# Another order for batch 0's front in a gated recurrence and MLP kernel: copies, exponentials, pieces and additions moved

## The chip, the cores and the metric

The kernel runs on one core of one Trainium2 chip. The metric is the device time of one execution in microseconds (us). Of three runs the median is 1902.07 us (1901.59 to 1902.87).

## The reference

Input is x of 4 batches x 1024 tokens x 1024 channels, a context of the same shape, two gates, a decay and a bonus per channel, and two weight matrices (4096 x 1024 and 1024 x 4096) with biases. What is computed:

```python
x = x + tanh(g_xattn) * wkv(w, u, layernorm(x), ctx)   # a scan over the tokens, per channel
X = layernorm(x).astype(float16)
D = gelu(X @ W0.T + bias0).astype(float16)             # exact gelu, 4096 wide
E = (D @ W1.T + bias1).astype(float16)
x = x + tanh(g_ffn) * E
```

wkv keeps a numerator p and a denominator q per channel; with k the normalised input and v the context, y = (p + e^(u+k) v) / (q + e^(u+k)), and p and q decay by e^w per token. The weights stay float32 in the reference; the kernel scales them by 1024 and splits each into a high and a low float16 part, so each product is two matmuls.

## The kernel before, in words

Each engine has its own program; they are tied by semaphores, and the order on each engine is written out by hand.

**Recurrence.** Tokens are along the free axis and channels on the partitions. A *unit* is one block of 128 channels (8 blocks) times a stretch of tokens of a batch. In batch 0 there are 24 units: 0 to 7 over tokens 0 to 255, 8 to 15 over 256 to 511, 16 to 23 over 512 to 1023. Per unit PE transposes normalised x into a PSUM bank of `front` (L1080), ACT takes the exponential (`exps`, L683), DVE does a product, two scans, two sums and a reciprocal (`unit`, L926 to L943), and POOL multiplies (L557) and adds the result to x in `X2` (`residual`, L561), saves the state (L576) and seeds a later unit's scans (`seed`, L540). In batch 0 x comes in as tiles T of 128 tokens: DVE takes moments (`stats_x`, L820 to L834), POOL the power -1/2 (`rstd_of`, L547), DVE the offset (`offset_x`, L851), ACT normalises (`norm_x`, L668), DVE adds a ramp (`lessen_x`, L860, reads the row `grow`, which comes by the DMA of `wrow` and ACT's Relu, L660). PE's transposes of a unit need all its tiles.

**Second layernorm.** After the additions, for each tile T of tokens PE transposes X2 to tokens (`tokens_x2`, L1101), DVE takes moments and an offset (L878), ACT or DVE normalises to float16 (`norm_x2`, L690 or L886), PE transposes back (`channels_x2`, L1119) and ACT copies it into XT (`copy_xt`, L699). The copies of tiles 0 and 1 come before PE's first early group, 2 and 3 before slot 25, 4 to 7 before slot 64.

**Projection.** A *group* is 16 matmuls (8 blocks x high and low part) into one of three banks of `accs`; ACT drains it with a gelu into DT. Batch 0 starts with 64 early groups of 256 columns (L1144, `gelu_early`, L740): slots K = 0 to 24 over the first quarter of the tokens, then both quarters mixed. Slots from 64 on have 512 columns (L1163, and L1185 for the second matrix). At slot 22 (`SECOND`) tiles 2 and 3 go through the second layernorm and tiles 4 to 7 of x are normalised; at 61 (`THIRD`) tiles 4 to 7 go through the second layernorm.

**Pieces.** A piece is one of the 32 blocks of the first matrix. SP loads it into a ring of five rows (`load_piece`, L365); ACT makes the high part (L730) and scales the row (L732), POOL subtracts (L588, `lo_piece`), SP stores both parts to `parts_dram` for later batches (L375). A group of block nb waits for lo_done > nb. Pieces 0 to 11 are prepared ahead of slot 0 (`WITH_UNIT`, `BEHIND`), 12 to 31 at the slots of `PREP_SLOT`. A load waits for the low part of the piece that had its ring row, and is issued three slots after that one's slot.

**Slots.** All engines run the same loop over slots. `UNIT_SLOT` says at which slot PE and ACT do a unit's transposes and exponentials, `ADD_SLOT` at which slot POOL's addition stands in its order. Within a slot ACT does: exponentials, copies, norm_x, norm_x2, the group's gelu, then its piece. POOL does: rstd, additions, then the low part. ACT needs a table load (1.28 us) whenever it changes between gelu and exponential. Engines wait for each other only through semaphores, so a slot has no fixed time.

Names that the change touches: `place_front` and `PREP_SLOT`, `channel_bank` and `channels_x2`, the first loads of SP, the order of POOL's, ACT's and DVE's lists ahead of slot 0 and at slots 22 and 25, and `keys`.

Of the kernel before, what the change touches and what calls it, by code (L numbers as in the profile page):

```python
# [9 lines left out]
F16 = mybir.dt.float16  # L10
# [53 lines left out]


def place_front():
    for i, (k, a) in enumerate(((1, 4), (1, 7), (1, 9), (1, 11), (7, 14), (7, 16), (12, 18), (12, 21))):
        UNIT_SLOT[CB + i], ADD_SLOT[CB + i] = k, a
    for i, (k, a) in enumerate(((31, 35), (32, 40), (36, 44), (40, 48), (45, 53), (49, 56), (52, 58), (56, 60))):
        UNIT_SLOT[2 * CB + i], ADD_SLOT[2 * CB + i] = k, a  # L70
    at = EXTRA
    for i, k in enumerate((43, 46, 49, 52, 56, 59, 62, 66, 69, 72, 76, 79, 82, 85, 89, 92)):
        UNIT_SLOT[FIRST + i] = at + k
    for i in range(HT):
        LN1_SLOT[2 * HT + i] = at + 33 + i
        LN1_SLOT[3 * HT + i] = at + 52 + 2 * i
    for h in range(2):
        MEAN_SLOT[2 + h] = at + 98 + 13 * h
    for i in range(HT):
        LN1_SLOT[2 * TILES + i] = at + 112 + 2 * i  # L80
    for b in (1, 2):
        at, n, T = EXTRA + SLOTS * b, FIRST + UNITS * b, TILES * (b + 1)
        for i, k in enumerate((1, 4, 8, 12, 16, 20, 24, 28, 37, 40, 44, 48, 52, 56, 60, 64)):
            UNIT_SLOT[n + i] = at + k
        for i in range(HT):
            LN1_SLOT[T + HT + i] = at + 20 + 2 * i
            if b + 2 < B:
                LN1_SLOT[T + TILES + i] = at + 112 + 2 * i
        for h in range(2):
            MEAN_SLOT[2 * (b + 1) + h] = at + 72 + 18 * h  # L90
    for n in range(FIRST, LAST):
        KEY_SLOT[n] = UNIT_SLOT[n] - 2 if (n - FIRST) % UNITS == 0 else UNIT_SLOT[n - 1]
        ADD_SLOT[n] = UNIT_SLOT[n] + 3
# [18 lines left out]

WITH_UNIT = ((0,), (1,), (2,), (3, 4), (5,), (6,), (7,), (8,))
BEHIND = (9, 10, 11)
PREP_SLOT = {12 + j: s for j, s in enumerate((0, 1, 3, 5, 7, 9, 10, 12, 14, 16, 18, 19, 21))}
PREP_SLOT.update({LAG + j: s for j, s in enumerate((33, 35, 37, 40, 43, 46, 49))})
PREP_AT = {k: g for g, k in PREP_SLOT.items()}
STORE_ORDER = (0, 1, 2, 3, 6, 8, 9, 7, 10, 11, 12, 13, 14, 4, 5, 24, 16, 17, 18, 19, 20, 21, 22, 23, 15, 25, 26,
# [21 lines left out]
def build(nc, x, xT, vT, consts, wrow, w0, w1, out):  # L140
# [6 lines left out]
    with ExitStack() as ctx:  # L147
# [110 lines left out]

        def channel_bank(T):

            return acc[2].bitcast(F16).rearrange("p (c t) -> p c t", c=CB) if T == 1 else back[:, :, :]

        def piece(g, part):

# [34 lines left out]
        def _(sp):  # L299
# [94 lines left out]


            load_x(0)
            sp.dma_start(grow[:, :], wrow).then_inc(s_wrow, 16)
            load_x(1)
            for n in range(2):
                load_v(n)  # L400
            for g in range(RING1):
# [121 lines left out]
        def _(pool):  # L523
# [86 lines left out]
            for n in range(4):  # L610
                seed(n)
            for n in range(CB):
                if n < CB - 1:
                    for g in WITH_UNIT[n]:
                        lo_piece(g)
                residual(n)
            rstd_of(0, 2)
            rstd_of(1, 0)
            rstd_of(1, 1)
            rstd_of(0, 3)  # L620
            for g in WITH_UNIT[CB - 1] + BEHIND:
                lo_piece(g)
            for b in range(B):
                for k in range(0 if b else -EXTRA, SLOTS):
                    K = EXTRA + SLOTS * b + k
                    if K == SECOND:
                        rstd_of(0, 4)
                        rstd_of(1, 2)
                        rstd_of(1, 3)
                        for T in range(5, 8):  # L630
                            rstd_of(0, T)
                    if K == THIRD:
                        for T in range(4, 8):
                            rstd_of(1, T)
                    if K + 1 in LN1_AT:
                        rstd_of(0, LN1_AT[K + 1])
                    if K == LN1_SLOT[TILES]:

                        pool.wait_ge(xn_ready, TILES)
                        nc.gpsimd.iota(ramp, [[-1, HALF]], base=0, channel_multiplier=0,  # L640
                                       allow_small_or_imprecise_dtypes=True).then_inc(ramp_ready, 1)
                    for n in ADDS_AT.get(K, ()):
                        residual(n)
                    if K in DEV_AT:
                        deviation(DEV_AT[K])
                    if K in PREP_AT:
                        lo_piece(PREP_AT[K])
                    if b == 0 and GROUPS1 - Q <= k < GROUPS1:
                        lo_piece(NB + k - GROUPS1 + Q)
                    if b == 0 and GROUPS1 <= k < SLOTS - 2 * Q and k % (2 * Q) < Q:  # L650
                        lo_piece(NB + Q * ((k - GROUPS1) // (2 * Q) + 1) + k % Q)

        @block.scalar
        def _(act):
# [1 line left out]
            act.dma_start(small[:, :], consts).then_inc(s_const, 16)  # L656
            act.wait_ge(s_const, 16)
            nc.scalar.activation(tg[:, :], gates, ACT.Tanh).then_inc(s_act0, 1)
            act.wait_ge(s_wrow, 16)
            nc.scalar.activation(grow[:, :], grow[:, :], ACT.Relu).then_inc(s_act0, 1)  # L660

            NORM_AT = {SECOND + 3: 4, SECOND + 5: 5, SECOND + 6: 6, SECOND + 8: 7}

# [93 lines left out]
                                     bias=b1[:, g // 2:g // 2 + 1], scale=1.0 / W_SCALE).then_inc(acc_drained, 1)  # L757

            norm_x(0)
            act.wait_ge(s_dve0, 2)  # L760
            nc.scalar.activation(decay[:, :], wn[:, :], ACT.Exp).then_inc(s_act0, 1)
            act.wait_ge(s_dve0, 4)
# [2 lines left out]
            for n in range(CB):  # L765
                exps(n)
                for g in WITH_UNIT[n]:
                    hi_piece(g)
            hi_piece(BEHIND[0])
            norm_x(2)  # L770
            norm_x2(0)
            norm_x(3)
            copy_xt(0)
            copy_xt(1)
            for g in BEHIND[1:]:
                hi_piece(g)
            for b in range(B):
                for k in range(0 if b else -EXTRA, SLOTS):
                    K = EXTRA + SLOTS * b + k
# [37 lines left out]
        def _(dve):  # L817
# [72 lines left out]
            def keys(n):  # L890
# [4 lines left out]
                m, r = norms[half % 2][:, :, 0], norms[half % 2][:, :, 1]  # L895
                if i == 0:
                    if b == 1:
                        normalised(dve, TILES - 2)
                        normalised(dve, TILES - 1)
                    else:  # L900
                        dve.wait_ge(dev_ready, 2 * (b - 1))
                    dve.wait_ge(ramp_ready, 1)
                else:

                    dve.wait_ge(y_done, n - 1)
# [116 lines left out]
            offset_x(2)  # L1022
            norm_x2(1)
            stats_x(3)
            lessen_x(2)
            offset_x(3)
            lessen_x(3)
            for b in range(B):
                for k in range(0 if b else -EXTRA, SLOTS):
                    K = EXTRA + SLOTS * b + k  # L1030
                    if K == SECOND:
                        stats_x(4)
                        stats_x2(2)
                        stats_x2(3)
                        norm_x2(2)
                        offset_x(4)
                        norm_x2(3)
                        for T in range(5, 8):
                            stats_x(T)
                            offset_x(T)  # L1040
                            lessen_x(T - 1)
                        lessen_x(7)
                    if K == THIRD:
                        for T in (4, 6):
# [30 lines left out]
        def _(pe):  # L1075
# [37 lines left out]

            def channels_x2(T):
                normalised(pe, T)
                if T > 1:
                    pe.wait_ge(xt_copied, T)
                for c in range(CB):
                    mm = nc.tensor.transpose(channel_bank(T)[:, c, :], xhs[T % 2][:, P * c:P * (c + 1)], ident16[:, :])  # L1119
                mm.then_inc(xt_done, 1)  # L1120
# [162 lines left out]
```

## Time and profile before

| | |
|---|---|
| median of 3 runs | 1902.07 us |
| profiled execution | 1903.1 us, its span 1901.3 us |
| PE busy | 1817.6 us (96%) |
| DVE / ACT / POOL busy | 860.0 / 580.2 / 354.4 us |
| second matrix, 4096 matmuls of 512 columns (L1185) | 886.7 us busy |
| first matrix, 3584 of 512 columns (L1163) | 775.5 us busy |
| first matrix, 480 records of 256 columns (L1144) | 55.4 us busy |
| mean granted clock of TensorE | 0.995 |

A span runs from the first to the last instruction on the core. The granted clock is a share of 2.4 GHz (0.50 is 1.2 GHz). Of the 40 slices of the span, PE is at 9 tenths or more in all from the eighth on; in the first seven it is at 2, 7, 7, 9, 7, 9 and 9. Ends of matmuls are modelled, so durations of single ones overlap; back to back ones start about 0.11 us apart for 256 columns at full clock.

### The profile page before, as it was taken

What the parts mean: (1) busy time and instruction counts of PE and PEld (TensorE: products, weight loads), DVE (VectorE), ACT (ScalarE), POOL (GpSimd) and SP (SyncE); (2) the same over time, 40 slices, a digit from 0 to 9 for tenths busy, and PEclk for the clock granted to TensorE, in tenths of its full rate; (3) what the DMA queues carried; (4) which work ended last, traced back from release to release, by engine and by line L of the source; (5) the groups of instructions that cost most, each with busy time, mean ns of one, the idle gap of its engine ahead of it and who ended that gap; (6) DMA issues with size and microseconds to landing.
All of it is one profiled execution on the core that took longest, in us unless ns stands there. A gap on an engine that the chain in (4) does not pass through costs nothing.

```text
span 1901.3 us, 21598 instructions
## 1 busy us (share of the span) xinstructions
PE 1817.6 (96%) x8920; PEld 879.9 (46%) x8920; DVE 860.0 (45%) x1028; ACT 580.2 (31%) x727; POOL 354.4 (19%) x374
## 2 busy tenths in 40 slices
PE   2779799999999999999999999999999999999999
PEld 0568444444444444444444444444444444444444
DVE  8769559897438767533216858632300000000000
ACT  6869235443414434211003434410001212200000
POOL 6656203655302212100001222200000000000000
PEclk9999899999999999999999999999999999999999
DMA  7696676877663542342353343324323211222330
GB/s 269 195 341 219 210 274 204 281 267 253 185 193 117 176 157 104 135 135 102 118 194 135 107 158 138 125 97 139 111 94 133 89 60 74 89 91 87 133 122 33
DMA packets 91149, 291.97 MB, mean 154 GB/s; under 512 B 13862, under 2 KB 26150, under 8 KB 83884
## 3 DMA queue, kind: packets, MB, share of 16 engines
q1 hardware_dynamic: 83132, 177.30, 28.3%
q10 hardware_dynamic: 7920, 113.30, 16.8%
q8 instruction: 70, 1.15, 0.3%
q14 instruction: 27, 0.22, 0.0%
HBM read 223.41 MB, written 67.16 MB: 153 GB/s over the span
## 4 chain that ended last, share of the span: by engine, by line
PE 78%; DVE 7%; issue 5%; POOL 5%; ACT 3%; DMA 1%; SPq 0%; DVEq 0%; POOLq 0%; ACTq 0%
PE accs L1185 38%; PE accs L1163 37%; POOL W L588 2%; POOL X L561 1%; PE accs L1144 1%; DVE scans L945 1%; DVE scans L928 1%; DVE scans L931 1%; DMA stage<-w_in 1%; POOL DT L588 1%; DVE stats L820 1%; DVE scans L943 1%; POOL scans L557 1%; ACT W L730 1%; PE front L1101 0%
## 5 line engine op out<-in xcount | busy, mean ns | idle before, releaser
L1185 PE MATMUL accs<-DT,W 128*128 128x512 f16 x4096 | 886.7, 379 | 0.0
L1163 PE MATMUL accs<-XT,W 128*128 128x512 f16 x3584 | 775.5, 379 | 1.1 <-ACT XT L699 1.1
L1185 PEld LDWEIGHTS accs<-DT,W 128*128 128x128 f16 x4096 | 400.8, 98 | 487.3 <-issue 6.8
L1163 PEld LDWEIGHTS accs<-XT,W 128*128 128x128 f16 x3584 | 350.9, 98 | 424.9 <-issue 1.8
L989 DVE SCALAR_TENSOR_TENSOR xo<-e,tg,xo 128x512 f32<-128x512 f16 x64 | 49.9, 782 | 633.9 <-ACT e L756 633.9
L748 ACT ACTIVATE DT<-accs,small 128x512 f16<-128x512 f32 x224 | 154.1, 688 | 490.1 <-PE accs L1163 489.6
L756 ACT ACTIVATE e<-accs,small 128x512 f16<-128x512 f32 x64 | 43.9, 686 | 651.0 <-PE accs L1185 649.3
L561 POOL TENSOR_TENSOR X<-X,scans 128x512 f32<-128x512 f32 (+1 forms) x72 | 94.2, 1308 | 472.0 <-DVE scans L948 470.1
L945 DVE RECIPROCAL scans<-front 128x512 f32<-128x512 f32 x48 | 160.8, 3350 | 0.0
L926 DVE SCALAR_TENSOR_TENSOR front<-front,tg,V 128x512 f32<-128x512 f32 (+1 forms) x72 | 48.6, 675 | 133.5 <-ACT front L683 133.4
L588 POOL TENSOR_TENSOR W<-stage,W 128x1024 f16<-128x1024 f32 x41 | 87.2, 2140 | 43.7 <-ACT stage L732 43.7
L928 DVE TENSOR_TENSOR_SCAN scans<-decay,scans,front 128x512 f32<-128x512 f32 (+1 forms) x72 | 83.0, 1152 | 0.7 <-POOL scans L540 0.7
L931 DVE TENSOR_TENSOR_SCAN scans<-decay,scans,front 128x512 f32<-128x512 f32 (+1 forms) x72 | 81.9, 1138 | 0.0
L683 ACT ACT_TABLE_LOAD x51 | 65.4, 1283 | 0.9
L981 DVE TENSOR_TENSOR XT<-X,total 128x512 f16<-128x512 f32 x48 | 30.2, 688 | 70.0 <-DMA total<-var_dram 70.0
L730 ACT ACTIVATE W<-stage 128x1024 f16<-128x1024 f32 x41 | 43.0, 1049 | 52.8 <-DMA stage<-w_in 52.8
L909 DVE TENSOR_TENSOR front<-X,xin 128x512 f32<-128x512 f32 x48 | 40.4, 841 | 38.8 <-DMA xin<-norms_dram 38.0
L1144 PE MATMUL accs<-XT,W 128*128 128x256 f16 x480 | 55.4, 274 | 2.5 <-ACT DT L740 2.5
L732 ACT ACTIVATE stage<-stage 128x1024 f32<-128x1024 f32 x52 | 55.0, 1058 | 1.7
L943 DVE RECIPROCAL scans<-front 128x256 f32<-128x256 f32 (+1 forms) x24 | 54.8, 2283 | 0.0
L820 DVE BATCH_NORM_STATS2 stats<-xin 128x6 f32<-128x512 f32 x64 | 40.9, 680 | 29.4 <-DMA xin<-x_in 29.4
L547 POOL TENSOR_TENSOR mv<-rstd,power 128x1 f32<-128x1 f32 x24 | 17.0, 707 | 188.5 <-DVE rstd L834 188.5
(100 smaller groups left out, 950.9 us busy)
## 6 DMA issues: line engine op xcount, KB each, us to landing
W<-parts_dram ACTq DMA_DIRECT2D x54, 2048.0 KB, 8.9
stage<-w_in SPq DMA_DIRECT2D x52, 512.0 KB, 5.1
parts_dram<-W SPq DMA_DIRECT2D x94, 256.0 KB, 5.1
xin<-x_in SPq DMA_DIRECT2D x32, 512.0 KB, 6.8
x_dram<-X SPq DMA_DIRECT2D x32, 512.0 KB, 3.6
xo<-x_dram SPq DMA_DIRECT2D x32, 512.0 KB, 4.2
out<-xo SPq DMA_DIRECT2D x32, 512.0 KB, 8.9
V<-vT_in SPq DMA_DIRECT2D x56, 256.0 KB, 5.0
```

Of the source, the lines that this page charges most:

```text
L561: nc.gpsimd.tensor_tensor(slot, slot, y, ALU.add).then_inc(x2_done, 1)
L588: nc.gpsimd.tensor_tensor(lo, staged, hi, ALU.subtract).then_inc(lo_done, 1)
L683: nc.scalar.activation(bank, bank, ACT.Exp, bias=shift[:, lack, c:c + 1]).then_inc(e_ready, 1)
L730: nc.scalar.activation(hi, staged, ACT.Copy, scale=W_SCALE).then_inc(hi_done, 1)
L748: nc.scalar.activation(DT[:, nb, HALF * half:HALF * (half + 1)], acc[m % BANKS], ACT.Gelu, bias=b0[:, nb:nb + 1], scale=1.0 / W_SCALE).the ...
L928: nc.vector.tensor_tensor_scan(S_q[:, 1:w + 1], decay[:, c:c + 1].to_broadcast([P, w]), E, S_q[:, 0:1], ALU.mult, ALU.add).then_inc(q_done, 1)
L931: nc.vector.tensor_tensor_scan(S_p[:, 1:w + 1], decay[:, c:c + 1].to_broadcast([P, w]), EV, S_p[:, 0:1], ALU.mult, ALU.add).then_inc(p_don ...
L943: nc.vector.reciprocal(S_q[:, 0:w], E).then_inc(y_done, 1)
L945: nc.vector.reciprocal(S_q[:, 0:w], E).then_inc(rec_done, 1)
L1144: mm = nc.tensor.matmul(acc[m % BANKS][:, 0:QUARTER], piece_block(nb, part, c), XT[:, c, QUARTER * quarter:QUARTER * (quarter + 1)], start ...
L1163: mm = nc.tensor.matmul(acc[m % BANKS], W[:, (nb // Q) % 2, part, nb % Q, P * c:P * (c + 1)], XT[:, c, HALF * half:HALF * (half + 1)], sta ...
L1185: mm = nc.tensor.matmul(acc[m % BANKS], W[:, s % 2, part, q, P * c:P * (c + 1)], DT[:, nb, HALF * half:HALF * (half + 1)], start=(nb == 0 ...
```

## The change

- `UNIT_SLOT` of units 8 to 15 goes one slot later (1 to 2, 7 to 8, 12 to 13), of units 22 and 23 too; some additions stand a slot later.
- `PREP_SLOT` of pieces 13 to 24 goes one slot later (18 by two, and piece 21 from 16 to 17, 24 from 21 to 22).
- Tile 7 of the second layernorm is transposed back into `front[0]`'s first bank and not into `back`, with the waits that go with it in `channels_x2` and `keys`.
- SP issues x's tile 1 ahead of `wrow`; ACT's Relu of it comes behind norm_x(0).
- POOL does pieces 8 and 9 ahead of unit 7's addition and of rstd of tile 3, and rstd of tiles 5 to 7 at slot 25 in place of 22.
- ACT does all three pieces behind the units, then norm_x2(0), copy_xt(0) and (1), and then norm_x(2) and (3).
- DVE does offset_x(3) ahead of lessen_x(2), and in tiles 5 to 7 lessen_x(T-1) ahead of offset_x(T).

```diff
-    for i, (k, a) in enumerate(((1, 4), (1, 7), (1, 9), (1, 11), (7, 14), (7, 16), (12, 18), (12, 21))):
+    for i, (k, a) in enumerate(((2, 5), (2, 7), (2, 10), (2, 12), (8, 14), (8, 16), (13, 19), (13, 21))):
         UNIT_SLOT[CB + i], ADD_SLOT[CB + i] = k, a
-    for i, (k, a) in enumerate(((31, 35), (32, 40), (36, 44), (40, 48), (45, 53), (49, 56), (52, 58), (56, 60))):
+    for i, (k, a) in enumerate(((31, 36), (32, 40), (36, 44), (40, 48), (45, 53), (49, 57), (53, 59), (57, 60))):
...
-PREP_SLOT = {12 + j: s for j, s in enumerate((0, 1, 3, 5, 7, 9, 10, 12, 14, 16, 18, 19, 21))}
+PREP_SLOT = {12 + j: s for j, s in enumerate((0, 2, 4, 6, 8, 10, 12, 14, 16, 17, 19, 21, 22))}
...
-            return acc[2].bitcast(F16).rearrange("p (c t) -> p c t", c=CB) if T == 1 else back[:, :, :]
+            bank = {1: acc[2], 7: front[0][:, 0, :]}.get(T)
+            return back[:, :, :] if bank is None else bank.bitcast(F16).rearrange("p (c t) -> p c t", c=CB)
...
             load_x(0)
+            load_x(1)
             sp.dma_start(grow[:, :], wrow).then_inc(s_wrow, 16)
-            load_x(1)
...
             for n in range(CB):
-                if n < CB - 1:
-                    for g in WITH_UNIT[n]:
-                        lo_piece(g)
+                for g in WITH_UNIT[n]:
+                    lo_piece(g)
                 residual(n)
             rstd_of(0, 2)
             rstd_of(1, 0)
             rstd_of(1, 1)
+            lo_piece(BEHIND[0])
             rstd_of(0, 3)
-            for g in WITH_UNIT[CB - 1] + BEHIND:
+            for g in BEHIND[1:]:
                 lo_piece(g)
...
                         rstd_of(1, 3)
+                    if K == LAG:
                         for T in range(5, 8):
                             rstd_of(0, T)
...
-            act.wait_ge(s_wrow, 16)
-            nc.scalar.activation(grow[:, :], grow[:, :], ACT.Relu).then_inc(s_act0, 1)
...
             norm_x(0)
+            act.wait_ge(s_wrow, 16)
+            nc.scalar.activation(grow[:, :], grow[:, :], ACT.Relu).then_inc(s_act0, 1)
...
-            hi_piece(BEHIND[0])
-            norm_x(2)
+            for g in BEHIND:
+                hi_piece(g)
             norm_x2(0)
-            norm_x(3)
             copy_xt(0)
             copy_xt(1)
-            for g in BEHIND[1:]:
-                hi_piece(g)
+            norm_x(2)
+            norm_x(3)
...
                     if b == 1:
-                        normalised(dve, TILES - 2)
+                        dve.wait_ge(xt_copied, TILES)
                         normalised(dve, TILES - 1)
...
+            offset_x(3)
             lessen_x(2)
-            offset_x(3)
             lessen_x(3)
...
                             stats_x(T)
+                            lessen_x(T - 1)
                             offset_x(T)
-                            lessen_x(T - 1)
...
                 normalised(pe, T)
-                if T > 1:
+                if T == 7:
+                    normalised(pe, 6)
+                elif T > 1:
                     pe.wait_ge(xt_copied, T)
```

## Rows read from the trace of the kernel before

**Rows 1.** Windows by stage: start:end, length, busy us by engine, PEclk, DMA share, GB/s.
```profile
103.50:116.02 12.52, 7.28 (x67) 6.05 (x64) 1.62 (x5) 9.49 (x13) 12.28 (x14) 0.99 1.02 369
...
140.19:201.10 60.91, 54.94 (x501) 48.90 (x499) 60.23 (x48) 50.30 (x66) 31.79 (x28) 1.00 0.68 232
...
222.38:1901.30 1678.92, 1670.17 (x7704) 756.07 (x7704) 686.88 (x782) 424.43 (x528) 229.01 (x222) 1.00 0.42 140
```
**Rows 2.** Waits of PE, 60 to 130 us: total us, times, longest.
```profile
PE front L1101 <- POOL X L561: 5.1, 1, 5.1
```
**Rows 3.** Timeline of PE: start us, us, engine, line, operation [idle before, releaser].
```profile
61.18 3.60 PE L1144 MATMUL accs<-XT,X 128*128 128x256 f16 x16 [4.20 <-ACT XT L699]
...
73.80 5.33 PE L1144 MATMUL accs<-XT 128*128 128x256 f16 x32 [2.90 <-ACT DT L740]
...
116.02 3.54 PE L1101 MATMUL front<-ident,X 128*128 128x128 f32 x16 [5.09 <-POOL X L561]
...
126.81 7.16 PE L1144 MATMUL accs<-XT,X 128*128 128x256 f16 x64 [1.12 <-ACT XT L699]
...
138.73 0.66 PE L1080 MATMUL front<-ident,xin 128*128 128x128 f32 x4 [1.27 <-DVE xin L860]
```
**Rows 4.** Timeline of ACT around slots 0 and 1.
```profile
53.85 1.18 ACT L690 ACTIVATE xh<-accs,offset,rstd 128x1024 f16<-128x1024 f32 x1
58.06 1.24 ACT L668 ACTIVATE xin<-xin,offset,rstd 128x1024 f32<-128x1024 f32 x1 [3.03 <-DVE offset L851]
...
60.11 1.01 ACT L699 ACTIVATE XT<-accs 128x1024 f16<-128x1024 f16 x1
...
66.51 0.47 ACT L740 ACTIVATE DT<-accs,small 128x256 f16<-128x256 f32 x1
66.88 1.05 ACT L730 ACTIVATE W<-stage 128x1024 f16<-128x1024 f32 x1
...
69.03 1.28 ACT L683 ACT_TABLE_LOAD   x1
70.33 1.54 ACT L683 ACTIVATE front<-front,shift 128x256 f32<-128x256 f32 x4
```
**Rows 5.** Timeline of POOL.
```profile
47.87 0.72 POOL L561 TENSOR_TENSOR X<-X,scans 128x256 f32<-128x256 f32 x1
...
56.26 1.52 POOL L547 TENSOR_TENSOR rstd<-rstd,power 128x1 f32<-128x1 f32 x1 [3.08 <-DVE rstd L834]
...
69.09 2.13 POOL L588 TENSOR_TENSOR W<-stage,W 128x1024 f16<-128x1024 f32 x1 [1.64 <-ACT stage L732]
...
115.24 0.72 POOL L561 TENSOR_TENSOR X<-X,scans 128x256 f32<-128x256 f32 x1
...
116.17 2.14 POOL L588 TENSOR_TENSOR DT<-xo,DT 128x1024 f16<-128x1024 f32 x1
```
**Rows 6.** Timeline of DVE.
```profile
7.92 1.29 DVE L820 BATCH_NORM_STATS2 stats<-xin 128x6 f32<-128x512 f32 x2 [1.55 <-DMA xin<-x_in]
...
52.03 0.20 DVE L878 TENSOR_SCALAR offset<-mv,rstd 128x1 f32<-128x1 f32 x1
...
56.09 1.28 DVE L860 SCALAR_TENSOR_TENSOR xin<-grow,negt,xin 128x1024 f32<-128x1024 f32 x1
...
73.34 1.75 DVE L943 RECIPROCAL scans<-front 128x256 f32<-128x256 f32 x1
...
77.37 1.75 DVE L943 RECIPROCAL scans<-front 128x256 f32<-128x256 f32 x1
...
137.39 1.28 DVE L860 SCALAR_TENSOR_TENSOR xin<-grow,negt,xin 128x1024 f32<-128x1024 f32 x1 [0.26 <-ACT xin L668]
```
**Rows 7.** Loads of pieces (L365) issued between 100 and 120 us.
```profile
DMA to landing us min/median/max: 4.9/6.8/8.3
```
**Rows 8.** Timeline of PE: the last transposes back.
```profile
218.85 0.61 PE L1119 MATMUL back<-ident,xh 128*128 128x128 f16 x8 [2.36 <-ACT XT L699]
220.66 0.61 PE L1119 MATMUL back<-ident,total 128*128 128x128 f16 x8 [1.21 <-ACT XT L699]
```

## The prediction

> **What bounds the kernel now.** I read the windows by stage first: from 222.38 us on, PE is busy 1670 of 1679 us at granted clock 1.00 [rows 1]. That part is matmuls at their rate, and the change only touches what comes before, so the question is by how much 222.38 moves. Next the waits of PE between 60 and 130 us: the longest is one of 5.1 us for POOL's additions [rows 2], and the timeline has one of 4.2 us for ACT's copy into XT [rows 3]. Then the timelines, engine by engine, to follow what PE waits for:
>
> - Start of the projection. The first early group starts at 61.18 [rows 3], behind copy_xt(1) at 60.11, which follows norm_x(3) at 58.06; that one waited for DVE's offset [rows 4]. So x's tile 3 holds up the copies that PE needs.
> - Units 8 to 15. POOL alternates low parts of pieces (2.13 us each) and additions (0.64 + 0.72 us), starting with piece 12 at 69.09; the addition of unit 15 ends at 115.96 and releases PE at 116.02 [rows 3, 5].
> - Tiles 4 to 7 of x. DVE's last lessen_x at 137.39 releases PE's unit 16 at 138.73 [rows 3, 6].
> - Units 16 to 23. DVE is busy 60.2 of 60.9 us [rows 1]: this stage cannot shrink, it only starts earlier or later.
> - The end: PE's transposes at 218.85 and 220.66 each wait for a copy out of one bank [rows 8].
>
> The path is thus ACT, POOL, ACT/DVE, DVE, ACT in turn.
>
> **The change part by part.** Times are those of the profiled execution (1903.1 us, span 1901.3; the median of the runs is 1902.07).
>
> *x's tile 1 ahead of wrow.* It now lands at 7.92 and DVE takes it at once [rows 6]. One place earlier it would land near 5.9, DVE is free at 6.4, so norm_x(0) moves from 9.36 to about 7.8; but the Relu of wrow (1 us) now stands between norm_x(0) and norm_x(1). Net 0.5 us earlier for unit 0. Bounds: -1.0 (no earlier landing, the Relu in the way) to +0.6. POOL now does piece 8 (2.1 us) ahead of the addition of unit 7: free at 44.9, done 47.0, addition ends 48.4 in place of 48.59 [rows 5]. So 0.2 us survive; I take 0.2.
>
> *Copies ahead of norm_x(2) and (3).* ACT does pieces 10 and 11 from 43.8 to 48.0, while it waited anyway, so they cost nothing. Their loads were issued at 36.5 and 40.2 and landed in some 5 us; if piece 11 came 4 us late it would start to cost. norm_x2(0) then waits for DVE's offset at 52.03 [rows 6] less 0.2, and starts at 52.1 (now 53.85, [rows 4]). PE's 8 transposes go from 53.35 to 54.4, the second 8 (behind DVE's norm, 54.4) to 55.5, and copy_xt(1) from 55.55 to 56.56: first group at 56.6, 4.6 us earlier. It took 3.60 us for 16 matmuls, against 1.75 later [rows 3]: that is half clock after little work, and I leave it so.
>
> *Units 8 to 15.* ACT: norm_x(2) and (3) 56.5 to 58.8, table load, gelu 60.3, piece 12 60.7 to 62.7, gelu, and only then (slot 2 in place of 1) the load of the exponential table (1.28) and exps at 64.5 instead of 70.33 [rows 4]. DVE starts unit 8 at 65.0 and at 4.04 us a unit (from one reciprocal to the next, [rows 6]) is done with 15 at 97.4; it is not late anywhere. Then pieces at 2.05 us (66.88 to 69.03 with a gap of 0.1), gelus at 0.37 (66.51 to 66.88), and per pair of exps 0.8 + 2 x 1.28 [rows 4]: ACT has pieces 13, 14, 15 ready at 69.8, 72.6, 75.3, 16 at 81.6, 17 at 84.4, 18 at 87.2, 19 at 93.4, 20 at 96.2, 21 at 98.6, 22 at 101.4.
> POOL from piece 12 (62.85) to the addition of unit 15: 11 pieces x 2.09 = 23.0, 5 additions with a seed x 1.58 = 7.9, 3 without x 1.44 = 4.3; waits for ACT 4.8 (piece 13), 0.7, 1.8 (16), 0.9 (19) = 8.2. Sum 43.4, so 106.3. Check of the method on the present order: 69.09 + 12 x 2.09 + 12.2 + waits of 9.2 = 115.6, against 115.96 [rows 5]. PE starts the tokens at 106.5, 9.5 us earlier: 6.2 by the earlier start, 2.1 by one piece less ahead of unit 15, 1 by shorter waits. PE itself waits for pieces 20 and 21 at 99.5 and 101.6, inside this.
>
> *Piece 24, now in slot 22.* Here something is given back. Today it is prepared before the tokens (POOL 116.17, [rows 5]) and nobody waits. Now ACT reaches it behind gelu 22, which is behind the tokens: tokens 106.5 to 110.0, group 22 to 111.7, gelu 111.9, high part 112.3 to 114.3, low part 114.4 to 116.5. Group 24 would otherwise start at 113.9: PE waits 2.6 us. copy_xt(3) ends at 119.9; slot 25 starts at 120.05 in place of 126.81 [rows 3], 6.8 us earlier. Bounds of the give-back: 0 (were ACT free earlier) to 2.6 + 1.7 (below); I take 2.6.
>
> *lessen_x(T-1) ahead of offset_x(T).* DVE no longer sits out POOL's rstd (0.55 us), but offset_x(7) now comes after lessen_x(6). lessen_x(4) 121.2; norm_x(5) sits behind gelu 26 at 124.1; lessen_x(5) 125.4; stats of 7 to 128.4; lessen_x(6) to 129.6; norm_x(7) 129.8; lessen_x(7) 131.1 to 132.4. From slot 25 that is 0.45 more than today's 10.58 (126.81 to 137.39). And rstd(7) now runs beside lessen_x(6): the one row in which rstd ran beside such an instruction has 1.52 us in place of 0.55 [rows 5, 6], so 0.5 more. Unit 16: 5.8 us earlier. Bounds -0.5 to +1.5 us against today's order.
> The Trainium skill ("SBUF — State Buffer", "Who interferes with whom") says that a VectorE instruction with two SBUF inputs and a GpSimd one that reads SBUF exclude each other for a whole instruction, which speaks against this reordering. By it rstd would end 1.28 + 0.55 us after lessen's start, by the row 1.7 after it: the sum would differ by 0.1 us, and the trace agrees with the rule.
>
> *Units 16 to 23.* Additions and units a slot later. Piece 26 now comes ahead of the addition of unit 16; by today's times its seed for unit 18 is then ready 0.1 us before DVE asks. Exps of 22 and 23 keep over 2 us of slack. 0, at most 0.7 lost (as large as the one seed wait DVE has now).
>
> *Tile 7 into its own bank.* PE's second transposes no longer wait for copy_xt(6): 219.4 instead of 220.66, and ACT's copies follow each other at 0.91 us: 221.5 in place of 222.38 [rows 1, 8], 0.9 us. Bounds 0 to 1.2.
>
> **Sum**: 5.8 + 0.9 = 6.7 us earlier. Profile 1903.1 - 6.7 = 1896.4; against the median 1902.07 - 6.7 = 1895.4. Behind 222.38 everything is placed by slots, so it moves along.
>
> **The rivals.**
> 1. *Clock, better.* The tokens run at half clock today (16 transposes in 3.54 us behind 5.1 us of idling [rows 2, 3]). The idle time is now 3.2 us. At full clock they and group 22 save 1.7 us: 1893.7. Against it: behind only 2.9 us of waiting at 73.80, 32 matmuls took 5.33 us where 3.5 is full speed [rows 3].
> 2. *Clock, worse.* By that same row the new wait of 2.6 us ahead of group 24 brings a stretch of half clock of its own, on the path: +1.7, 1897.1.
> 3. *DMA.* From 103.5 to 116 the DMA share is 1.02 [rows 1]. If the same bytes can't come 9.5 us earlier and pieces 20 to 24 land some 4 us too late, 1899.4. Against it: loads of pieces land in at most 8.3 us even there [rows 7], and each is issued 9.5 us or more before ACT needs it.
> 4. *Slower.* The same place taken further: SP's queue is in order, stores of pieces wait for earlier stores, and a load behind one of them is late. Piece 24 is issued after piece 19's low part, at 95.7; the change turns to a loss once it lands after about 119 (high and low part 4.1 us, then group 24 later than today's 123.3). That is 23 us for a load; at 30 us it gives 1902.1 + 7 = 1909. Nothing in the rows comes near.
>
> **How the numbers follow.** Forecast 0.50 (own range 1893.5 to 1897.3), rival 1 0.12, rival 2 0.17, rival 3 0.14, rival 4 0.07. Within 0.2%, about what a measurement of this kernel can tell, is 1898.3 to 1905.9: faster = 0.50 + 0.12 + 0.16 = 0.78; same = rival 3 and the end of 2 = 0.15; slower 0.07. Range 1892.4 to 1899.8: it takes in rivals 1 and 2 and most of 3.
>
> **What would show it.** Early groups start near 56.6; exps of unit 8 near 64.5; tokens near 106.5; PE waits 2 to 3 us for POOL ahead of group 24; slot 25 near 120; unit 16 near 133; the long stretch near 215.7 with the last two sets of transposes close together. Wrong, if tokens start after 110 with ACT or POOL waiting for DMA, or if the long stretch has gained new gaps.

## Result and the profile after

The changed kernel runs in 1900.92 us (median of 12 runs, 1895.70 to 1903.17), the kernel before, beside it, in 1904.53 us (12 runs, 1901.59 to 1906.98): ratio 0.998 [0.9972, 0.9988], 3.6 us between the medians. The profiled execution took 1898.66 us, span 1896.9. The forecast was 1895.4 within 1892.4 to 1899.8, so the time lies 1.1 us above the range. The direction was right, a little over half of the gain came.

Timeline of PE in the changed kernel (start us, us, engine, line, operation, [idle before, releaser]); the lines answer to [rows 3, 8]:
```profile
56.31 6.56 PE L1147 MATMUL accs<-XT,X 128*128 128x256 f16 x32 [1.12 <-ACT XT L699]
...
106.73 3.57 PE L1102 MATMUL front<-ident,X 128*128 128x128 f32 x16 [3.00 <-POOL X L562]
...
116.85 3.58 PE L1147 MATMUL accs<-XT,DT 128*128 128x256 f16 x16 [2.61 <-POOL DT L589]
...
121.99 7.16 PE L1147 MATMUL accs<-XT,X 128*128 128x256 f16 x64 [1.12 <-ACT XT L699]
...
134.86 0.66 PE L1081 MATMUL front<-ident,xin 128*128 128x128 f32 x4 [2.21 <-DVE xin L861]
...
214.97 0.61 PE L1122 MATMUL back<-ident,xh 128*128 128x128 f16 x8 [2.36 <-ACT XT L699]
215.41 0.62 PE L1122 MATMUL front<-ident,total 128*128 128x128 f16 x8
```
The first early group is 4.87 us earlier than before, the tokens (the 16 transposes in slot 22) 9.29 us, and slot 25 only 4.82 us: 4.5 us of the lead are lost between 106.73 and 121.99. There PE waits 2.61 us for POOL's low part of piece 24, and the group behind it takes 3.58 us. Unit 16 is 3.87 us earlier, and the last two sets of transposes stand side by side.

The long stretch, from the same view over 217 to 1901 us:
```profile
217.61 113.34 PE L1166 MATMUL accs<-XT,W 128*128 128x512 f16 x512 [1.57 <-ACT XT L699]
330.79 117.58 PE L1188 MATMUL accs<-DT,W 128*128 128x512 f16 x544
448.61 1.10 PE L1131 MATMUL front<-total,share 128*128 128x512 f32 x2 [0.25 <-DVE scans L949]
449.54 20.88 PE L1188 MATMUL accs<-DT,W 128*128 128x512 f16 x96
```
and in the kernel before:
```profile
222.38 112.01 PE L1163 MATMUL accs<-XT,W 128*128 128x512 f16 x512 [1.12 <-ACT XT L699]
334.23 117.58 PE L1185 MATMUL accs<-DT,W 128*128 128x512 f16 x544
453.94 1.10 PE L1128 MATMUL front<-total,share 128*128 128x512 f32 x2 [2.13 <-DVE scans L948]
```
It starts 4.77 us earlier. Its first 512 matmuls take 1.33 us more: the same work at a lower clock. At 448.61 is the first mean, the first place at which PE needs a result of DVE's from inside the stretch. Both kernels do the 544 matmuls ahead of it in 117.58 us, and then PE waits for DVE, 0.25 us in the changed kernel and 2.13 us before. DVE starts unit 24, the first one inside the stretch, here (changed kernel, then before):
```profile
261.23 0.76 DVE L927 SCALAR_TENSOR_TENSOR front<-front,tg,V 128x512 f32<-128x512 f32 x1 [7.22 <-ACT front L683]
```
```profile
264.67 0.76 DVE L926 SCALAR_TENSOR_TENSOR front<-front,tg,V 128x512 f32<-128x512 f32 x1 [9.89 <-ACT front L683]
```
So of 4.77 us 3.44 are left at unit 24. From its start to the first mean DVE takes 187.38 us in this profile and 189.27 us in that of the kernel before.

One thing about the profile of the kernel before: in it x's tile 1 came late, at 7.92 [rows 6]. Three other profiles with the same order ahead of slot 0 (tile 7's bank alone, the slots alone, and the kernel before with fills, all below) have this line at 7.01, 7.05 and 7.01, the first of them as
```profile
7.01 1.28 DVE L821 BATCH_NORM_STATS2 stats<-xin 128x6 f32<-128x512 f32 x2 [0.89 <-DMA xin<-x_in]
```
and their first early group starts at 60.26 to 60.30, not 61.18. So about 0.9 of the 4.87 us that the first group is earlier belongs to this one profile and not to the change, and places of two single profiles should not be compared more closely than that.

Windows by stage of the changed kernel (columns as in [rows 1]):
```profile
94.20:106.73 12.53, 8.25 (x74) 6.66 (x71) 5.02 (x9) 10.29 (x14) 12.29 (x14) 1.00 1.02 376
136.32:197.22 60.90, 54.93 (x501) 48.91 (x499) 60.24 (x48) 50.26 (x66) 31.81 (x28) 0.99 0.70 231
...
217.61:1896.90 1679.29, 1671.51 (x7704) 756.20 (x7704) 686.25 (x784) 424.14 (x528) 229.15 (x222) 1.00 0.42 140
```
The middle line is [rows 1]'s 60.91 us again, DVE busy 60.24. The last one is 0.37 us longer than before's 1678.92: the span's 4.4 us are 4.77 less 0.37.

Windows of PE alone around group 24 and the stretch's start (length, busy and matmuls, granted clock, DMA share, GB/s):
```profile
116.00:117.00 1.00, 0.15 (x1) 0.95 0.02 8
117.00:118.00 1.00, 1.00 (x6) 0.50 0.13 41
118.00:119.00 1.00, 1.00 (x7) 0.50 1.06 184
...
215.00:220.00 5.00, 3.43 (x22) 0.59 0.95 370
220.00:225.00 5.00, 5.00 (x18) 0.73 0.58 144
```
Behind the wait for piece 24 the granted clock is 0.50, the 1.2 GHz level. It is low once more where the long stretch begins.

From the timelines of the changed kernel: ACT's exponentials of unit 8, then POOL with the low part of piece 24 and rstd of tiles 6 and 7, then DVE with lessen_x(6) and offset_x(7):
```profile
64.70 1.54 ACT L683 ACTIVATE front<-front,shift 128x256 f32<-128x256 f32 x4
```
```profile
114.67 2.12 POOL L589 TENSOR_TENSOR DT<-xo,DT 128x1024 f16<-128x1024 f32 x1 [1.93 <-ACT xo L732]
...
126.22 0.55 POOL L548 TENSOR_TENSOR rstd<-rstd,power 128x1 f32<-128x1 f32 x1 [8.92 <-DVE rstd L835]
130.44 1.52 POOL L548 TENSOR_TENSOR rstd<-rstd,power 128x1 f32<-128x1 f32 x1 [3.68 <-DVE rstd L835]
```
```profile
130.28 1.28 DVE L861 SCALAR_TENSOR_TENSOR xin<-grow,negt,xin 128x1024 f32<-128x1024 f32 x1
132.00 0.21 DVE L852 TENSOR_SCALAR offset<-mv,rstd 128x1 f32<-128x1 f32 x1 [0.44 <-POOL rstd L548]
```
The rstd of tile 7 takes 1.52 us on POOL while DVE does lessen_x(6), and offset_x(7) waits for it. The rstd of tile 6, with DVE idle, takes 0.55 us.

### The profile page after: what moved, and what is told of

It is laid out like the page before. It is cut to its first block, busy times and chain, and to the rows that moved or that the text cites. A ratio compares the mean times of both kernels' runs of the same rounds, so it can differ in the third digit from the quotient of the medians.

```text
span 1896.9 us, 21598 instructions
## 1 busy us (share of the span) xinstructions
PE 1821.1 (96%) x8920; PEld 880.9 (46%) x8920; DVE 861.1 (45%) x1028; ACT 579.5 (31%) x727; POOL 353.8 (19%) x374
## 4 chain that ended last, share of the span: by engine, by line
PE 78%; DVE 7%; issue 5%; POOL 5%; ACT 3%; DMA 1%; POOLq 0%; DVEq 0%; ACTq 0%
PE accs L1188 38%; PE accs L1166 37%; POOL W L589 2%; PE accs L1147 2%; POOL X L562 1%; DVE scans L946 1%; POOL DT L589 1%; DVE scans L929 1%; DVE scans L932 1%; DMA xin<-x_in 1%; DVE stats L821 1%; DMA stage<-w_in 1%; POOL scans L558 1%; PE front L1102 0%; POOL total L571 0%
## 5 line engine op out<-in xcount | busy, mean ns | idle before, releaser
L990 DVE SCALAR_TENSOR_TENSOR xo<-e,tg,xo 128x512 f32<-128x512 f16 x64 | 48.8, 765 | 632.5 <-ACT e L756 632.5
```

## Experiments

Theory: the front's new order sets the gain, and it is cut by the wait for piece 24 and by the half clock behind it. Rivals: the clock would have been low anyway and the wait is all; or it is the new order of lessen_x and offset_x; or what is won in front is not worth its face value behind 217 us. Places are read from each kernel's profile, ratios come from repeated runs beside the kernel before. A *fill* below is a row of matmuls whose result nobody reads, put where PE would wait.

**Piece 24 before the tokens again** (on the changed kernel). Pieces 23 and 24 at slots 20 and 21 instead of 21 and 22, and unit 15's addition at slot 20:
```diff
-... (13, 19), (13, 21))):
+... (13, 19), (13, 20))):
-PREP_SLOT = {... (..., 16, 17, 19, 21, 22))}
+PREP_SLOT = {... (..., 16, 17, 19, 20, 21))}
```


> The changed kernel with pieces 23 and 24 at slots 20 and 21 and the addition of unit 15 at slot 20, so that piece 24 is prepared ahead of the tokens again without standing in front of that addition. Theory (the shortfall of about 2 us against my 6.7 sits at piece 24: PE waits 2.6 us for its low part and then runs group 24 at half clock, 3.6 us instead of 1.75): tokens stay at 106.7 +- 0.3, group 24 starts at 113.9 and not 116.85, slot 25 near 117.3 instead of 121.99, unit 16 near 130.3 instead of 134.86, span 1892 to 1893.5, ratio to the kernel before 0.9955. Rival (the bytes of the pieces can't come earlier, the DMA rings are full between 100 and 113 us): piece 24 lands late, ACT waits for it, the tokens or group 24 come as late as now, and the ratio stays at 0.998.

Measured 1896.26 us, ratio 0.9961 [0.9949, 0.9974].
```profile
106.08 2.69 PE L1102 MATMUL front<-ident,X 128*128 128x128 f32 x16 [3.01 <-POOL X L562]
...
113.49 1.91 PE L1147 MATMUL accs<-XT,DT 128*128 128x256 f16 x16
...
116.97 7.16 PE L1147 MATMUL accs<-XT,X 128*128 128x256 f16 x64 [1.12 <-ACT XT L699]
...
447.55 1.12 PE L1131 MATMUL front<-total,share 128*128 128x512 f32 x2 [2.52 <-DVE scans L949]
448.49 22.57 PE L1188 MATMUL accs<-DT,W 128*128 128x512 f16 x96
```
No wait, group 24 in 1.91 us, slot 25 another 5.0 us earlier: 2.6 of it are the wait, 1.7 the faster group 24, and 0.7 were won ahead of it. The tokens are not later for piece 24 in front of them. In the runs the ratio is 0.9961 against 0.998, though the two intervals just touch. That is less than was expected (0.9955, a span of 1892 to 1893.5 us; the profiled one is 1895.4). Of 3.4 us at the stretch's start 1.1 are left at the first mean, where PE now waits 2.52 us and then runs 96 matmuls in 22.57 us, not 20.88; in the first 2 us of these the granted clock is 0.50. DVE starts unit 24 at
```profile
257.90 0.76 DVE L927 SCALAR_TENSOR_TENSOR front<-front,tg,V 128x512 f32<-128x512 f32 x1 [9.97 <-ACT front L683]
```
That is still 3.3 us ahead of the changed kernel. What is missing at the mean is DVE's path from there, 189.65 us against 187.38. Against the kernel before (189.27 us) nearly all of the lead comes through: 6.8 us at unit 24, 6.4 at the mean.

**The wait stays, PE is kept at work in it.** 24 matmuls of 128x256 into a bank that is free, whose result nobody reads:
```diff
+                    if K == LAG - 1:
+                        fill(K, 24)
```


> The changed kernel with 24 matmuls of 256 columns whose result nobody reads put ahead of group 24, into the unused half of its bank. Theory (the half clock of group 24 comes from PE's idling of 2.6 us): the wait for piece 24 is filled, group 24 takes 1.75 to 2.0 us instead of 3.58, slot 25 comes 1.6 to 1.8 us earlier (120.3), span near 1895.2, ratio near 0.997. Rival (the clock falls for the wait and half clock of the tokens 10 us before, whatever PE does here): group 24 stays at 3.6 us and nothing moves; or the fill itself delays group 24 and the time is longer.

```profile
113.60 2.78 PE L1143 MATMUL accs<-XT,ident 128*128 128x256 f16 x24
116.38 1.92 PE L1154 MATMUL accs<-XT,DT 128*128 128x256 f16 x16
...
119.86 7.16 PE L1154 MATMUL accs<-XT,X 128*128 128x256 f16 x64 [1.12 <-ACT XT L699]
```
POOL's low part of piece 24 is no earlier than this allows:
```profile
114.19 2.13 POOL L589 TENSOR_TENSOR DT<-xo,DT 128x1024 f16<-128x1024 f32 x1 [2.87 <-ACT xo L732]
```
Group 24 still can't start before 116.3, and takes 1.92 us, not 3.58, at a granted clock of 1.00. This shows that 1.7 us of the place's loss are clock and come from PE's idleness: piece and other engines are the same. Ratio 0.9976 [0.9967, 0.9985], which can't be told from the changed kernel's 0.998 [0.9972, 0.9988]: what these 1.7 us alone are worth to the whole kernel is not shown. In the profile the stretch starts 2.2 us earlier, unit 24 2.5 us, the first mean 0.5 us (DVE's path again, 189.34 us), and behind the mean (2.21 us of waiting, then 96 matmuls in 22.44 us) the rest is gone.

**Offset ahead of lessen again**, in tiles 5 to 7:
```diff
-                            lessen_x(T - 1)
                             offset_x(T)
+                            lessen_x(T - 1)
```


> The changed kernel with offset_x(T) ahead of lessen_x(T-1) for tiles 5 to 7 again, as before. Theory (moving the offset behind lessen costs about 1 us, from norm_x(6) and norm_x(7) starting late and from rstd of tile 7 taking 1.52 us beside lessen_x(6)): from slot 25 to unit 16 it takes 11.9 us as before instead of 12.87, rstd of tile 7 0.55 us, span 0.9 to 1.0 shorter than the changed kernel's, ratio 0.9975. Rival (DVE saves its waits for rstd and the two orders come out even): 12.6 to 12.9 us from slot 25 to unit 16.

```profile
119.74 7.16 PE L1147 MATMUL accs<-XT,X 128*128 128x256 f16 x64 [1.12 <-ACT XT L699]
...
131.66 0.66 PE L1081 MATMUL front<-ident,xin 128*128 128x128 f32 x4 [1.26 <-DVE xin L861]
```
From slot 25 to unit 16 11.92 us, as before the change; the changed kernel has 12.87. So this part costs 0.95 us at its place. The ratio of 0.9966 [0.9954, 0.9979] (5 runs) is better than that term explains, but its interval overlaps the changed kernel's. The profiled execution also had its tokens and the two groups behind them at full clock, 5.5 us for all three; five other profiles with the same wait of 3.0 us ahead of the same PE work take 6.8 to 7.1 us. Whether the other runs had that too is not known.

**Tile 7's own bank alone**, on the kernel before (with the waits that go with it):
```diff
-            return acc[2]... if T == 1 else back[:, :, :]
+            bank = {1: acc[2], 7: front[0][:, 0, :]}.get(T)
```


> The kernel before with one part of the change alone: tile 7's transposes back go into front[0]'s first bank. Theory: the two last sets of transposes are 0.45 us apart, the long stretch of matmuls starts 0.8 to 0.9 us earlier (221.5 instead of 222.38); but PE has done less in the last 5 us, so its first groups run longer at half clock (1166-line matmuls at half clock for 4.5 to 5 us instead of 3) and about 0.9 us of it is given back: span within 0.3 us of 1901.3, ratio 1.000. Rival (my forecast): the clock is as before and the span is 0.9 us shorter, ratio 0.9995.

```profile
204.09 3.68 PE L1102 MATMUL front<-ident,X 128*128 128x128 f32 x16 [7.83 <-POOL X L562]
...
221.84 113.14 PE L1166 MATMUL accs<-XT,W 128*128 128x512 f16 x512 [1.50 <-ACT XT L700]
```
17.75 us from the tokens of slot 61 to the stretch, before it is 18.64: the 0.9 us are there. The 512 matmuls take 113.14 us against 112.01, which would take them back, as was expected. But that the bank is the cause is not shown: without a fill at this place these 512 matmuls take 112.01, 112.10 and 113.49 us in the profiles with the old bank and 112.06 to 113.44 in six with the new one. Ratio 0.9992 [0.9983, 1.0001]; the runs cannot tell it from nothing.

**The front order alone, and the slots alone**, both on the kernel before. The first takes only the order of SP, ACT, DVE and POOL ahead of slot 0:
```diff
-            hi_piece(BEHIND[0])
-            norm_x(2)
+            for g in BEHIND:
+                hi_piece(g)
             norm_x2(0)
-            norm_x(3)
             copy_xt(0)
             copy_xt(1)
-            for g in BEHIND[1:]:
-                hi_piece(g)
+            norm_x(2)
+            norm_x(3)
```
(with SP's first loads, Relu, POOL's pieces 8 and 9 and offset_x(3) moved as in the change)

> The kernel before with the new order ahead of slot 0 alone (SP's first loads, POOL's pieces 8 and 9, ACT's three pieces and copies ahead of norm_x(2) and (3), DVE's offset_x(3)); slots, bank and the order at slot 22 as before. Theory (most of the gain is the earlier start, and with the old slots piece 24 is ready ahead of the tokens): first group near 56.4, tokens near 110 (5 to 6 us earlier than 116.02; the changed kernel has 106.7), no wait ahead of group 24, unit 16 near 133, so 1 to 2 us ahead of the changed kernel's 134.86 although the tokens come 3 us later; ratio 0.9965 to 0.9975. Rival (the gain of the front hangs on the later slots as well): tokens later than 112, ratio above 0.998.

The second takes only the slots:

```diff
-... ((1, 4), (1, 7), (1, 9), (1, 11), (7, 14), (7, 16), (12, 18), (12, 21)) ...
+... ((2, 5), (2, 7), (2, 10), (2, 12), (8, 14), (8, 16), (13, 19), (13, 21)) ...
-PREP_SLOT = {... (0, 1, 3, 5, 7, 9, 10, 12, 14, 16, 18, 19, 21))}
+PREP_SLOT = {... (0, 2, 4, 6, 8, 10, 12, 14, 16, 17, 19, 21, 22))}
```
(with the later slots of units 16 to 23, and POOL's rstd of tiles 5 to 7 placed at slot 25). Read against each other, the two lists show that pieces 18, 19, 20 and 23 go two slots later, not 18 alone.

> The kernel before with the new UNIT_SLOT, ADD_SLOT and PREP_SLOT alone (and rstd of tiles 5 to 7 at slot 25, without which POOL's order would stand in its own way). Theory (the slots win 2 to 3 us at the tokens by one piece less ahead of unit 15's addition, and lose it again by the wait for piece 24 and half clock behind it): tokens 113 to 114, PE waits 2 to 3 us for POOL ahead of group 24, unit 16 within 1.5 us of 138.73, ratio 0.9990 to 1.0010. Rival: the slots bring their 2 us through, ratio 0.9985 or less.

PE with the front order alone, and then with the slots alone:
```profile
110.99 3.68 PE L1100 MATMUL front<-ident,X 128*128 128x128 f32 x16 [5.08 <-POOL X L561]
...
218.52 113.49 PE L1162 MATMUL accs<-XT,W 128*128 128x512 f16 x512 [1.12 <-ACT XT L697]
...
451.94 1.10 PE L1127 MATMUL front<-total,share 128*128 128x512 f32 x2 [2.52 <-DVE scans L947]
```
```profile
111.86 2.96 PE L1102 MATMUL front<-ident,X 128*128 128x128 f32 x16 [3.00 <-POOL X L561]
...
122.03 2.81 PE L1145 MATMUL accs<-XT,DT 128*128 128x256 f16 x16 [2.60 <-POOL DT L588]
...
138.73 0.66 PE L1081 MATMUL front<-ident,xin 128*128 128x128 f32 x4 [1.27 <-DVE xin L861]
```
The slots bring the tokens 4.2 us forward and lose all of it at group 24: unit 16 at 138.73, as in [rows 3]; ratio 1.001 [1.0002, 1.0019]. The front order brings unit 16 to 134.07, 4.66 us forward. There the parts add up: 4.66 + 0.0 - 0.95 for the order of offsets = 3.7, and the changed kernel has 3.87. That they agree to 0.2 us is partly luck, since the profile of the kernel before began about 0.9 us late. The stretch starts 3.86 us forward with the front order alone; its last transposes back ran at 1.01 us each instead of 0.61, and it lacks the bank. In the runs the front order alone has 0.9987 [0.9978, 0.9995], less than was expected of it (0.9965 to 0.9975): by its profile it gives back 1.5 us at the stretch's start (113.49 us for 112.01), and behind the first mean its 96 matmuls take 22.57 us.

**Early piece 24 with the old order of offsets, then the fills, then all.** The first combines the two edits above:

> Piece 24 and unit 15's addition as in e1, and offset_x(T) ahead of lessen_x(T-1) as in e3. Theory (the two losses lie one behind the other on the path and add up): tokens to unit 16 22.8 us instead of 28.1 in the changed kernel (e1 had 23.75, e3's order saves another 0.95), the long stretch of matmuls starts 4.3 us before the changed kernel's 217.6, near 213.2, ratio 0.9950 to 0.9957. Rival (what is won ahead of slot 64 is eaten by DVE at the first mean, where PE already waits 2.5 us in e1 and e3): the stretch starts near 213.2 but the span stays at e1's 1895 and the ratio at 0.996.

The second keeps only piece 24's edit and fills four waits, the third has it all. The calls are placed like this (abridged):
```diff
+    fill(K, 26)     # ahead of the tokens in slot 22
+    fill(K, 66)     # ahead of those in slot 61
+    fill(K, 18)     # ahead of tile 6's transposes back in slot 64
+    fill(K, 10)     # behind tile 7's
```


> e1 with matmuls whose result nobody reads in PE's four long waits: 26 ahead of the tokens at slot 22, 66 ahead of those at slot 61, 18 ahead of the transposes back of tile 6 and 10 behind those of tile 7. Theory (what the clock costs at the three places comes from PE's idling and lies on the path): tokens at 1.9 instead of 2.7 to 3.6 us, tiles 4 to 7 about 2 us faster from 196.5 to the long stretch, and unit 24 comes 40.7 to 41.2 us after the start of that stretch instead of 43.7: together 4 to 5 us less than e1, ratio near 0.994. Rival (the clock is not on the path there, or DVE's wait at the first mean takes it back): the ratio stays within 0.001 of e1's 0.9961.

> e6 with DVE's order of e3: the version the experiments point to. Theory: all terms add up, e6 less 0.95 us, ratio 0.9930 to 0.9940. Rival: DVE is the bound from unit 24 to the first mean and PE's wait there grows instead; ratio as e5 or e6 alone.

Measured: 1896.64 us (1890.92 to 1897.3), ratio 0.9954 [0.9941, 0.9968]; 1892.74 us, 0.9937 [0.9925, 0.9949]; and 1889.68 us (4 runs, 1889.02 to 1890.59), 0.9922 [0.9909, 0.9936], the lowest of all. The profiled execution of the first is its lowest run, 1890.92 us, and so no measure of it. PE of the last:
```profile
103.02 3.00 PE L1143 MATMUL accs<-XT,ident 128*128 128x256 f16 x26
106.20 1.97 PE L1102 MATMUL front<-ident,X 128*128 128x128 f32 x16 [0.18 <-POOL X L562]
...
128.88 0.66 PE L1081 MATMUL front<-ident,xin 128*128 128x128 f32 x4 [1.27 <-DVE xin L861]
...
210.69 110.68 PE L1173 MATMUL accs<-XT,W 128*128 128x512 f16 x512 [0.49 <-ACT XT L699]
...
440.46 1.10 PE L1131 MATMUL front<-total,share 128*128 128x512 f32 x2 [1.68 <-DVE scans L949]
```
The tokens take 1.97 us instead of 3.57, the 512 matmuls 110.68 us instead of 113.34. The granted clock over the span is 1.000 (changed kernel 0.993). The fills are clear in the runs: 0.9954 [0.9941, 0.9968] without them and 0.9922 [0.9909, 0.9936] with them, nothing else changed. The order of offsets is not: its steps, 0.9961 to 0.9954 and 0.9937 to 0.9922, lie within intervals that overlap.

**The fills of the end alone** (18 and 10, on the changed kernel), and **all of them on the kernel before** (44, 66, and 18, 8 and 6 at the end, with the same helper):
```diff
+    fill(K, 18)     # slot 64, ahead of tile 6's transposes back
+    fill(K, 10)     # behind tile 7's
```


> The changed kernel with the unread matmuls at slot 64 only: 18 ahead of tile 6's transposes back, 10 behind tile 7's. Theory (part of what tile 7's own bank wins is lost because the long stretch starts at half clock): the stretch starts as in the changed kernel, 10.9 to 11.0 us behind the tokens of tiles 6, but from there to unit 24 it takes about 41 us instead of 43.6; span 2 to 2.5 us under the changed kernel's 1896.9, ratio 0.9968. Rival (the clock there does not hang on PE's last microseconds, or the fills delay the transposes): distance to unit 24 stays above 42.3, ratio 0.998.

> The kernel before with matmuls whose result nobody reads in PE's long waits: 44 ahead of the tokens at slot 22, 66 ahead of those at slot 61, 18, 8 and 6 around the last transposes back. Theory (half clock behind waits costs the kernel before as well, and differs from run to run, which is a good part of its spread): tokens 1.97 instead of 3.54 us at both places, unit 24 about 41 us behind the start of the long stretch instead of 42.3, 3.5 to 4.5 us in all, ratio near 0.998, spread of the runs under 3 us where the kernel before has 5 to 7. Rival (only the changed kernel has a clock problem): ratio 1.000.

The changed kernel with the end's fills:
```profile
216.71 110.68 PE L1173 MATMUL accs<-XT,W 128*128 128x512 f16 x512 [0.49 <-ACT XT L699]
```
Two short fills give the stretch's start its full clock: 110.68 us for 113.34, ratio 0.9957 [0.9945, 0.997]. The runs gained more than was expected (0.9968) and than the 2.3 us between the two profiled spans; why is open. On the kernel before all fills give 1899.78 us, 0.9983 [0.9975, 0.9992], as much as the whole change gives (0.998): its stretch starts 2.87 us earlier, at 219.51, and PE still waits 2.37 us at the first mean. The expected narrow spread did not come (1898.93 to 1904.96).

**A fill ahead of the first mean** (on the kernel that has it all):
```diff
+                if half == 2:
+                    for _ in range(24): nc.tensor.matmul(<back, unread>, ident16, ident16, ...)
```


> e7 with 24 more unread matmuls ahead of the first mean (around 438 us), where PE waits 1.7 us for DVE. Theory (a wait of under 2 us does not cost clock by itself in e7, whose groups after it run at full rate): no change, ratio 0.992 to 0.9925. Rival: e1, e2 and e4 ran 96 matmuls behind that wait in 22.5 instead of 20.9 us, and if that happens in most runs the fill wins 1 us: ratio 0.9915.

1890.42 us, 0.9933 [0.9921, 0.9944], no gain. The wait of 1.68 us there becomes 0.44, the mean stays where it was (440.71, without the fill 440.46), and a later wait for DVE grows from 1.06 to 2.03 us: DVE, not the clock, sets this place.

## Why the prediction was wrong

Step by step, in the profile:

- **Early groups, exponentials, tokens: right.** 56.31 (56.6), 64.70 (64.5), 106.73 (106.5). Norm_x(0) moved to 7.63, and unit 7's addition ends at 48.15 (48.4), in the kernel before at 48.59. The gain here looks larger than it is, because tile 1 came late in the profile that it is counted from.
- **Piece 24: the step that failed.** It said "PE waits 2.6 us ... I take 2.6". The wait is 2.61 us; the term lacks what the wait does. Group 24 runs at half clock, 3.58 us instead of 1.9, and slot 25 starts at 121.99, not 120.05: 1.94 us late, 1.7 of it clock and 0.2 the tokens' start. It was written down as rival 2 at 1.7 us and given 0.17. The row cited for it, 5.33 us behind 2.9 us of idling [rows 3], was the nearest row to this very wait and should have set the sum. The sum even kept half clock for the tokens behind their wait, and not for this one. Each of the four profiles with this wait unfilled shows it (3.58, 3.47, 3.47, 2.81 us); the one that fills it has 1.92, and the one in which it is gone 1.91.
- **Order of lessen_x and offset_x: right.** 12.87 us from slot 25 to unit 16 as summed (11.92 + 0.45 + 0.5), with the rstd of 1.52 us where it was put. Taking it back gives 11.92.
- **Units 16 to 23 and tile 7's bank: right.** 65.0 us from unit 16 to slot 61's tokens in both; 17.75 instead of 18.64 us from there to the stretch. The stretch starts 4.77 us earlier where 6.7 stood, and in these two profiles the difference is the 1.94 us above.
- **"Behind 222.38 everything ... moves along": the second step that failed.** 1.33 us are lost in the stretch's first 43 us, in which PE comes from less work at a lower clock (the fills give them back, with 1.3 more). So 3.44 us are left at unit 24. The profile hides this: up to the first mean 1.89 us come back, since DVE goes from unit 24 to it in 187.38 us, before in 189.27; after the mean 0.9 us are lost until 559.12, and from there on both kernels run 1337.8 and 1337.7 us. But those 1.89 us are luck. Of 14 profiles with the same instructions on this path 12 take 188.8 to 189.7 us, and only this one and the lowest run of the early piece 24 with the old order of offsets take 187.3 to 187.4. In the others the lead over the kernel before is the same at unit 24 and at the first mean to within 0.5 us. Where most of the difference arises can be read. Up to unit 30 the six profiles laid side by side agree to 0.03 us. Unit 31's exponentials stand on ACT behind a piece, and its load lands late or early; in the kernel before, then the changed one:
```profile
348.82 1.06 ACT L730 ACTIVATE W<-stage 128x1024 f16<-128x1024 f32 x1 [1.19 <-DMA stage<-w_in]
```
```profile
343.73 1.06 ACT L730 ACTIVATE W<-stage 128x1024 f16<-128x1024 f32 x1 [0.40 <-DMA stage<-w_in]
```
Counted from unit 24 that is 84.15 and 82.50 us, and unit 31 starts on DVE at 88.37 and 86.72 us. Over all 14 profiles the one lies between 82.50 and 84.15 and the other follows 4.2 us behind it; the two short ones have it earliest. The rest, up to 1 us, comes with the last unit ahead of the mean. Why the load lands when it does stays open.
- **DMA: right to put it behind.** At a share of 1.02, 9.3 us earlier, no engine waits for a piece's load between 90 and 125 us. (Inside the long stretch ACT does, see above.)
- **The base.** The forecast was tied to a median of 1902.07 from three runs; these are the lowest three of the twelve that are known now, with 1904.53. Of the 5.5 us between forecast and result 2.5 are this: counted from 1904.5 the forecast would have been 1897.9, and its range would have held the result. The other 3.1 us are the gain that was too large (6.7 instead of 3.6 between medians). The two failed steps, 1.94 and 1.33 us, leave 3.4 of the 6.7. That this fits the 3.6 so well is partly luck too, as what the stretch's start costs differs by over 1 us from profile to profile.

What bounds the gain: of the changed kernel's parts, the front order makes the lead at unit 16. The slots are worth nothing while piece 24 waits behind the tokens, the order of lessen_x and offset_x costs 0.95 us, and of the bank's 0.9 us the runs show nothing. The stretch's start costs 1.4 to 2.8 us of clock with either bank (112.01 to 113.49 us for 110.68) unless the waits ahead of it are filled.

## What to carry to other kernels

A new wait of TensorE costs its length and, by the nearest row that shows the same idling, the clock of what follows: put both in the sum. Work that is moved earlier in front of a long stretch is worth what is left of the lead where the other engine starts its path inside it; read that place, and how much its path varies between profiles, before you believe a single one. Where a wait can't be removed, matmuls that nobody reads can keep the clock, as long as they end before the releaser does; try them on the unchanged kernel too, where they gave as much as this whole change. A median of three runs was 2.5 us too low here, more than a third of the gain that was forecast.

## What the runs showed of the hardware

- Behind a wait of 2.06 to 2.61 us for piece 24 the granted clock was 0.50 and 16 matmuls took 2.81 to 3.58 us, in four profiles of four; with the wait filled or gone they took 1.91 and 1.92.
- It is not certain. Behind a wait of 3.0 us the tokens and the two groups behind them took 6.8 to 7.1 us in five profiles and 5.5, at a granted clock of 1.00, in a sixth in which PE does the same up to there. (The tokens alone took 3.57, 3.48, 3.33, 2.69, 2.45 and 1.97 us; where they were short, but for the last, the clock fell later and the groups paid.) At the first mean, behind waits of 2.0 to 2.5 us, 96 matmuls took 20.88 us in two profiles and 21.4 to 22.6 in seven.
- Whether this makes the spread of the runs is not shown. It was 7.5 us for the changed kernel (12 runs), 1.6 (4 runs), 2.6 (5) and 4.0 us (5) for the three kernels with early piece 24 and fills, and 6.0 us (11 runs) with fills on the kernel before.
- A [128,1] power on POOL took 1.52 us instead of 0.55 beside a DVE instruction with two inputs in SBUF. The same pairing shows ahead of the first mean: `add_out` on DVE (the last layer's sum, L989, L990) took 1.84 us in the kernel before and 2.63 with piece 24 early, beside POOL's low part of a piece; in the changed kernel it took 0.74, and there the low part took 2.36 us and not 2.13.
